# First loads in order of need, edge tables made by GpSimd in the first node steps, and bias products of two edge tiles issued together

**Profiler page.** One profiled execution on the slowest core, in us unless ns is written; L12 is line 12 of the kernel. 1 busy time (PEld: TensorE's weight loads), 2 busy tenths in 40 slices (PEclk: granted clock), 3 DMA queues, 4 the chain that ended last, 5 costly groups with the idle time before them and its releaser, 6 DMA issues. The chain is left out here.

```text
span 2187.9 us, 41203 instructions
## 1 busy us (share of the span) xinstructions
PE 2038.2 (93%) x9823; PEld 1437.6 (66%) x9823; DVE 2049.7 (94%) x6456; ACT 1769.8 (81%) x4576; POOL 1423.8 (65%) x1747
## 2 busy tenths in 40 slices
PE   2999999999999999999997999999999999999991
PEld 1777777777777767777764666666666666666661
DVE  6899999999999999999996799999999999999986
ACT  2999999999999999999986566767666676667662
POOL 1556656656566565665886577777777777777734
PEclk9999999999999999999998999999999999999995
DMA  4499999999999999999997323333333333333311
GB/s 145 123 274 279 280 268 280 278 282 272 279 276 277 273 272 277 280 275 277 300 282 181 117 86 110 109 110 105 104 104 110 111 106 107 98 111 107 111 60 48
DMA packets 124231, 412.66 MB, mean 189 GB/s; under 512 B 22056, under 2 KB 23638, under 8 KB 124130
## 3 DMA queue, kind: packets, MB, share of 16 engines
q0 software_dynamic: 56592, 177.02, 37.6%
q1 hardware_dynamic: 67538, 234.61, 28.3%
HBM read 259.34 MB, written 155.48 MB: 190 GB/s over the span
## 5 line engine op out<-in xcount | busy, mean ns | idle before, releaser
L1377 PE MATMUL y_ps<-wd_sb,hTe 128*128 128x257 f32 x3136 | 791.5, 395 | 0.0
L1377 PEld LDWEIGHTS y_ps<-wd_sb,hTe 128*128 128x128 f32 x3136 | 567.0, 191 | 149.9 <-issue 84.2
L1164 ACT ACTIVATE xn<-xt,xbias,rsqrt 128x256 f32<-128x256 f32 x784 | 406.6, 589 | 34.3 <-DVE xbias L580 29.5
L428 POOL TENSOR_TENSOR rsqrt<-rsqrt,nhalf 128x8 f32<-128x8 f32 (+1 forms) x200 | 328.5, 1643 | 15.6
L426 POOL TENSOR_TENSOR rsqrt<-moments,guard 128x8 f32<-128x8 f32 (+1 forms) x200 | 43.6, 218 | 416.5 <-DVE moments L571 412.8
L1202 ACT ACTIVATE prodT<-y_ps 128x256 f32<-128x256 f32 x784 | 287.6, 371 | 11.7 <-PE y_ps L1377 11.7
L562 DVE BATCH_NORM_STATS2 xstats<-xt 128x6 f32<-128x256 f32 x784 | 274.4, 414 | 9.6 <-DMA xt<-in_x 9.6
L530 POOL DMA_INDIRECT out_rows<-ut,idx_b x197 | 248.6, 1262 | 53.0 <-issue 53.0
L1267 ACT COPY vs<-y_ps 128x528 f32<-128x528 f32 x197 | 117.5, 596 | 188.2 <-PE y_ps L1449 117.0
L660 DVE TENSOR_TENSOR wy<-y_ps,lns_bc 128x514 f32<-128x514 f32 x392 | 248.3, 675 | 11.6 <-ACT prodT L1202 11.6
L500 POOL DMA_INDIRECT xt<-in_x,idx_b x197 | 215.3, 1093 | 59.6 <-issue 58.2
(11 more groups left out here) (187 smaller groups left out, 3939.1 us busy)
## 6 DMA issues: line engine op xcount, KB each, us to landing
xt<-in_x SPq DMA_DIRECT2D x196, 512.0 KB, 6.7
ut<-in_x POOLq DMA_DIRECT2D x100, 512.0 KB, 7.2
out_rows<-ut SPq DMA_DIRECT2D x100, 512.0 KB, 6.0
vs<-in_x POOLq DMA_DIRECT2D x96, 512.0 KB, 6.8
out_rows<-vs SPq DMA_DIRECT2D x96, 512.0 KB, 5.6
states<-acc SPq DMA_DIRECT2D x49, 536.0 KB, 3.4
xt<-in_x,idx_b POOLq DMA_INDIRECT x197, 2.9
out_rows<-ut,idx_b POOLq DMA_INDIRECT x197, 2.5
```

Of the source, the lines that this page charges most:

```text
L428: nc.gpsimd.tensor_tensor(rsqrt2[:, b, lo:hi], rsqrt2[:, b, lo:hi], nhalf[:, lo:hi], ALU.pow).then_inc(rsqrt_ready, 1)
L1164: last = nc.scalar.activation(xn[:, b, r * F:(r + 1) * F], xt[:, j % XS, r * F:(r + 1) * F], ACT.Identity, bias=xbias[:, b, r:r + 1], scal ...
L1377: last = nc.tensor.matmul(y_ps[:, r, 0:F + 1], hT[:, b, (C * r + c) * P:(C * r + c + 1) * P], wd_sb[:, c, :], start=False, stop=(c == C - 1))
```

**Starting point.**

- median of 3 runs: 2186.9 us (2186.42 to 2188.48)
- profiled execution, its own time: 2190.24 us
- its span: 2187.9 us
- busy over the span: PE 93%, PEld 66%, DVE 94%, ACT 81%, POOL 65%
- mean DMA rate: 189 GB/s

**Computes.**

```python
h = jnp.maximum(_layernorm(x, axis=-1), 0.0)
q = (h @ Wq + bq).reshape(n, H, D); k = (h @ Wk + bk).reshape(n, H, D); v = (h @ Wv + bv).reshape(n, H, D)
score = jnp.einsum('ehd,ehd->eh', q[src], k[dst]) / np.sqrt(D)
m = jax.ops.segment_max(score, dst, num_segments=n)
a = jnp.exp(score - m[dst])
sa = a / jax.ops.segment_sum(a, dst, num_segments=n)[dst]
rst = jax.ops.segment_sum(v[src] * sa[..., None], dst, num_segments=n).reshape(n, HD)
skip = h @ Wskip + bskip
gate = sigmoid(concatenate([skip, rst, skip - rst], axis=-1) @ Wg + bg)
rst = gate * skip + (1.0 - gate) * rst
rst = layernorm(rst) * ln_scale + ln_bias
out = x + where(rst > 0, rst, prelu_alpha * rst)
```

**Patch.**

1. SyncE loads what the node weights need first (`w_skip`, gate rows, three vectors), then `x` blocks 2 to 4, then the value weights and remaining vectors, and the query and key weights last, each group under its own semaphore. `x_bias` of blocks 0 and 1 moves ahead of VectorE's wait.
2. The edge lists are loaded from GpSimd's queue. The edge tables are made by GpSimd, in seven parts: part 0 and 1 before its loop, parts 2 to 6 at its steps 1 to 5. Comparisons of keys become a subtraction and a max-and-add; the transposes on TensorE that spread the end keys and flags become a store to DRAM and a broadcast load. VectorE drops those operations from its setup (lines 736 to 771 and 788 to 796) and keeps three small ones after its node loop.
3. In the edge stage the bias products of two tiles are issued together, between the query and the key products; their scores have two places, one in each bank, and are copied by ScalarE in two parts.

```diff
-        fix_cont = sb("fix_cont", [P, 2, H])
+        fix_cont = sb("fix_cont", [P, 2])
+        key_row = sb("key_row", [P, P])
...
-        score_ps = vs_ps[:, 1, 0, HV:HV + R * H].rearrange("p (r h) -> p r h", h=H)
+        score_ps = [vs_ps[:, m, 1, HV:HV + 2 * R].rearrange("p (r h) -> p r h", h=2) for m in range(2)]
+        end_flags = nc.dram_tensor("end_flags", [P, 2], fp32, kind="Internal").ap()
+        end_keys = nc.dram_tensor("end_keys", [P, 1], fp32, kind="Internal").ap()
...
-        NLOAD = 7 + 6 * C
+        NLOAD = 4 + C
+        late_loaded = sem("late_weights_loaded")
+        NLATE = 3 + C
+        edge_loaded = sem("edge_weights_loaded")
+        NEDGE = 4 * C
...
+            for c in range(C):
+                sp.dma_start(wskip_sb[:, c, 0:F], w_skip[c * P:(c + 1) * P, :]).then_inc(loaded, 16)
             sp.dma_start(gate_rows[:, :, :], w_gate.rearrange("(o a f) c -> o (a f c)", o=1, a=3).to_broadcast([P, 3 * F])).then_inc(loaded, 16)
+            for row, vec, n in ((bskip_bc, b_skip, F), (bgate_bc, b_gate, 1), (lns_bc, ln_scale, F)):
+                sp.dma_start(row[:, 0:n], vec.rearrange("(o f) -> o f", o=1).to_broadcast([P, n])).then_inc(loaded, 16)
+            for k in range(2, AHEAD):
+                sp.dma_start(xt[:, k, :], block_rows(x, k)).then_inc(x_loaded[k], 16)
             for c in range(C):
-                for w_sb, w in ((wskip_sb[:, c, 0:F], w_skip), (wq_sb[:, c, :], w_q), (wk_sb[:, c, :], w_k)):
-                    sp.dma_start(w_sb, w[c * P:(c + 1) * P, :]).then_inc(loaded, 16)
-                sp.dma_start(wv_sb[:, c, :, 0:D], w_v[c * P:(c + 1) * P, :].rearrange("p (h d) -> p h d", h=H)).then_inc(loaded, 16)
-            for row, vec, n in ((bskip_bc, b_skip, F), (bv_bc, b_v, F), (lns_bc, ln_scale, F), (lnb_bc, ln_bias, F),
-                                (alpha_bc, prelu_alpha, 1), (bgate_bc, b_gate, 1)):
-                sp.dma_start(row[:, 0:n], vec.rearrange("(o f) -> o f", o=1).to_broadcast([P, n])).then_inc(loaded, 16)
+                sp.dma_start(wv_sb[:, c, :, 0:D], w_v[c * P:(c + 1) * P, :].rearrange("p (h d) -> p h d", h=H)).then_inc(late_loaded, 16)
+            for row, vec, n in ((bv_bc, b_v, F), (lnb_bc, ln_bias, F), (alpha_bc, prelu_alpha, 1)):
+                sp.dma_start(row[:, 0:n], vec.rearrange("(o f) -> o f", o=1).to_broadcast([P, n])).then_inc(late_loaded, 16)
+            for c in range(C):
+                for w_sb, w in ((wq_sb[:, c, :], w_q), (wk_sb[:, c, :], w_k)):
+                    sp.dma_start(w_sb, w[c * P:(c + 1) * P, :]).then_inc(edge_loaded, 16)
             for col, vec in ((bq_col, b_q), (bk_col, b_k)):
                 for c in range(C):
-                    sp.dma_start(col[:, c:c + 1], vec[c * P:(c + 1) * P].rearrange("(p o) -> p o", o=1)).then_inc(loaded, 16)
+                    sp.dma_start(col[:, c:c + 1], vec[c * P:(c + 1) * P].rearrange("(p o) -> p o", o=1)).then_inc(edge_loaded, 16)
...
-            sp.wait_ge(table_step, 1)
...
-            for k in range(2, AHEAD):
-                sp.dma_start(xt[:, k, :], block_rows(x, k)).then_inc(x_loaded[k], 16)
             steady(sp, step, 0, BLOCKS + 5)
...
+                if isinstance(k, int) and 1 <= k <= 5:
+                    edge_tables(k + 1)
...
+            table_count = [0]
+
+            def chain(ins):
+                table_count[0] += 1
+                ins.then_inc(table_step, 1)
+                pool.wait_ge(table_step, table_count[0])
+
+            def same_key(out, lower, upper):
+
+                chain(nc.gpsimd.tensor_tensor(out, lower, upper, ALU.subtract))
+                chain(nc.gpsimd.tensor_scalar(out, out, -1.0, 1.0, ALU.max, ALU.add))
+
+            def edge_tables(part):
+
+                key = nat_f[:, 0, 1:TP + 1]
+                first_key, before_key, last_key = nat_f[:, 0, 1:2], nat_f[:, 0, 0:1], nat_f[:, 0, TP:TP + 1]
+                eq_next, in_head, cont, row = (nat_f[:, n, 0:TP] for n in range(1, 5))
+                all_head = in_head[:, TP - 1:TP]
+                cont_g = cont.rearrange("p (g r) -> p g r", r=R)
+                tiles = rows_idx[:, 0:G, :].rearrange("p g (n r) -> p g n r", n=3)
+                if part == 0:
+                    chain(nc.gpsimd.memset(meta[:, :, 0:SEQ + 1], -BIG))
+                    chain(nc.gpsimd.memset(meta[:, G, SEQ + 1:META], 0.0))
+                    chain(nc.gpsimd.memset(fix_mask[:, :], -BIG))
+                    chain(nc.gpsimd.memset(rows_idx[:, G, 0:R], 0))
+                    chain(nc.gpsimd.memset(rows_idx[:, G, 2 * R:3 * R], int(SKIP_ROW)))
+                    pool.wait_ge(edges_loaded, 16 * 7)
+                    chain(nc.gpsimd.tensor_copy(nat_f[:, 0, 0:TP + 2], nat[:, 1, 0:TP + 2]))
+                    same_key(in_head, first_key.to_broadcast([P, TP]), key)
+                    same_key(fix_cont[:, 0:1], before_key, first_key)
+                    chain(nc.gpsimd.tensor_copy(fix_cont[:, 1:2], all_head))
+                if part == 1:
+                    same_key(eq_next, key, nat_f[:, 0, 2:TP + 2])
+                    same_key(cont, nat_f[:, 0, 0:TP], key)
+                    chain(nc.gpsimd.memset(cont[:, 0:1], 0.0))
+                if part == 2:
+                    pool.dma_start(end_keys[:, :], first_key).then_inc(ends_stored, 16)
+                    pool.dma_start(end_flags[:, :], fix_cont[:, :]).then_inc(ends_stored, 16)
+                    chain(nc.gpsimd.tensor_tensor(row, eq_next, in_head, ALU.add))
+                if part == 3:
+                    pool.wait_ge(ends_stored, 32)
+                    pool.dma_start(fix_seq[:, :], end_flags.rearrange("(o p) s -> o (p s)", o=1).to_broadcast([H, 2 * P])).then_inc(ends_loaded, 16)
+                    pool.dma_start(key_row[:, :], end_keys.rearrange("(o p) s -> o (p s)", o=1).to_broadcast([P, P])).then_inc(ends_loaded, 16)
+                    chain(nc.gpsimd.tensor_scalar(row, row, SKIP_ROW, None, ALU.mult))
+                    chain(nc.gpsimd.tensor_tensor(row, row, key, ALU.add))
+                if part == 4:
+                    chain(nc.gpsimd.tensor_copy(tiles[:, :, 0, :], nat[:, 0, 0:TP].rearrange("p (g r) -> p g r", r=R)))
+                    chain(nc.gpsimd.tensor_scalar(tiles[:, :, 1, :], key.rearrange("p (g r) -> p g r", r=R), float(N - 1), None, ALU.min))
+                    chain(nc.gpsimd.tensor_copy(tiles[:, :, 2, :], row.rearrange("p (g r) -> p g r", r=R)))
+                    chain(nc.gpsimd.tensor_copy(rows_idx[:, G, R:2 * R], first_key.to_broadcast([P, R])))
+                    chain(nc.gpsimd.tensor_tensor(fix_keys[:, 0:1], all_head, eq_next[:, TP - 1:TP], ALU.mult))
+                    chain(nc.gpsimd.tensor_scalar(fix_keys[:, 0:1], fix_keys[:, 0:1], SKIP_ROW, None, ALU.mult))
+                    chain(nc.gpsimd.tensor_tensor(fix_keys[:, 0:1], fix_keys[:, 0:1], first_key, ALU.add))
+                if part == 5:
+                    chain(nc.gpsimd.tensor_copy(rows_idx[:, G, 2 * R:2 * R + 1], fix_keys[:, 0:1]))
+                    chain(nc.gpsimd.tensor_scalar(fix_keys[:, 2:3], all_head, -1.0, 1.0, ALU.mult, ALU.add))
+                    for h in range(H):
+                        chain(nc.gpsimd.tensor_scalar(meta[:, 0:G, h * (R + 1) + 1:(h + 1) * (R + 1)], cont_g, 1.0, BIG, ALU.subtract, ALU.mult))
+                    chain(nc.gpsimd.tensor_copy(meta[:, 0:G, SEQ + 1:META], cont_g))
+                if part == 6:
+                    pool.wait_ge(ends_loaded, 32)
+                    chain(nc.gpsimd.tensor_scalar(fix_mask[:, 0:2 * P], fix_seq[:, :], 1.0, BIG, ALU.subtract, ALU.mult))
+                    chain(nc.gpsimd.tensor_scalar(fix_same[:, 0, :], key_row[:, :], first_key, None, ALU.is_equal))
+                    nc.gpsimd.tensor_scalar(fix_same[:, 1, :], key_row[:, :], last_key, fix_keys[:, 2:3], ALU.is_equal, ALU.mult).then_inc(table_ready, 1)
+
+            for k in range(2):
                 pool.wait_ge(xmv_ready, k + 1)
-                if k == 2:
-                    pool.wait_ge(xn_ready, 1)
                 rsqrts(k, k % 2, 0, R)
+            for n, vec, at in ((0, src, 0), (1, dst, 1)):
+                pool.dma_start(nat[0:FULL, n, at:at + TP], vec[0:FULL * TP].rearrange("(p m) -> p m", m=TP)).then_inc(edges_loaded, 16)
+                pool.dma_start(nat[FULL:FULL + 1, n, at:at + LEFT], vec[FULL * TP:E].rearrange("(p m) -> p m", p=1)).then_inc(edges_loaded, 16)
+            ends = dst[0:FULL * TP].rearrange("(p m) -> p m", m=TP)
+            pool.dma_start(nat[1:FULL + 1, 1, 0:1], ends[:, TP - 1:TP], allow_slow_non_contiguous=True).then_inc(edges_loaded, 16)
+            pool.dma_start(nat[0:FULL - 1, 1, TP + 1:TP + 2], ends[1:FULL, 0:1], allow_slow_non_contiguous=True).then_inc(edges_loaded, 16)
+            pool.dma_start(nat[FULL - 1:FULL, 1, TP + 1:TP + 2], dst[FULL * TP:FULL * TP + 1].rearrange("(p m) -> p m", p=1)).then_inc(edges_loaded, 16)
+            edge_tables(0)
+            pool.wait_ge(xmv_ready, 3)
+            pool.wait_ge(xn_ready, 1)
```

(120 more changed lines are left out.)

**Predicted.** The prediction took the kernel as bound in sequence by VectorE's setup, a full node stage, then TensorE in the edge stage. It summed 2186.9 - 21 + 5 - 15 to about 2156 us, range 2142 to 2171.

**After the run.** The kernel now needs 1.2% less time.

| | before | after |
|---|---|---|
| median | 2187.3 us (4 runs, 2186.42 to 2188.48) | 2160.43 us (4 runs, 2158.63 to 2162.5) |
| profiled execution, its span | 2187.9 us | 2157.7 us |
| busy, PE / DVE / ACT / POOL | 93 / 94 / 81 / 65% | 93 / 95 / 82 / 68% |

The ratio is 0.9875, with a 95% interval of 0.9861 to 0.9889: 26.9 us less.

A forecast was written before the change was run, and what follows sets the result against it.

The forecast's parts named there:

- 21 us gained in the setup: VectorE's setup: it enters its node loop about 21 us earlier, near 31 us, all of it on the path.
- 5 given back by GpSimd: Node loop steps 1 to 5: the tables add work on GpSimd, whose roots VectorE needs within the step; 5 us lost.
- 15 gained in the edge stage: Edge stage, limited by TensorE: 0.3 us saved a step in 49 steps, about 15 us.
- The tables (8.1 us): VectorE's setup: the edge tables, which held it from 32.20 to 40.29, leave it, 8.1 us.
- the masks (1.8): End of VectorE's setup: the masks leave it, some 1.8 us more.
- the wait for x block 2 (3.8): VectorE's setup: the wait for block 2, which stood behind the slow edge loads, goes, about 3.5 us.
- the wait for the first weights: Start of VectorE's setup: the wait ends near 8.5 us instead of VectorE beginning at 16.10, about 7.5 us saved.
- 0.3 us a step: Edge stage, TensorE: saving per step from two packs and a wait gone, over 49 steps.
- 0.1 to 0.2 us for each of two packs: Edge stage, TensorE: issuing two bias pairs in one pack saves about 0.1 to 0.2 us, two packs a step.
- the 0.17: Edge stage, TensorE: one bias pair in a step waits 0.17 us for ScalarE's copy, and that wait goes.
- The way it could have gone wrong: Edge stage: the pack delays kT for VectorE, 0.5 us a step, 25 us; with node stage 5 us worse, about 2196 us.

**Why the prediction was right, and which of its terms were not.**

The forecast was 2156 us, in a range of 2142 to 2171, as the sum of three terms: 21 us gained in the setup, 5 given back by GpSimd, 15 gained in the edge stage. The time is 2160.43 us, 26.9 less than before (ratio 0.9875, 0.9861 to 0.9889) where 31 was forecast. The direction held for all three terms, and so did the mechanism of the first two; in the third, one of the savings that I named does not exist. The sizes erred against each other: the setup gave 4.0 us less than forecast, GpSimd's work took 3.3 more, the edge stage gave 4.2 more. That the sum came within 4.4 us is in part luck.

**Main cause.** Two gains of like size and one loss. VectorE enters the node loop 17.0 us earlier (at 34.57 us instead of 51.60) and leads by 17.9 at its block 3; 8.3 us of that are lost by block 7 to GpSimd's table work; and the edge stage is 19.2 us shorter (934.5 us instead of 953.7) because four bias products go in one pack. Behind that stage 1.0 us is lost. The traces' remaining 2.3 us are a slower execution of the kernel before. With the same table work cut into 13 small parts the kernel took 2151.22 us (ratio 0.9827) and kept its lead of 18 us; with the packs split into pairs again it took 2181.85 us (ratio 0.9968), 20 us more than the changed kernel.

**The setup, said to give 21 us: it gave 17.0.** The tables (8.1 us), the masks (1.8) and the wait for x block 2 (3.8) left VectorE as read from the profile; its remaining setup ran some 0.6 us longer beside GpSimd's work. The mis-sized part is the wait for the first weights: I put its end near 8.5 us; it ended at 12.15, a gain of 3.95 us and not 7.5. I had counted the bytes that are needed and not those queued right behind them. With blocks 2 to 4 held back until the first weights had landed, VectorE began at 9.33, in one execution; with them queued, at 12.15, 10.81 and 10.57 in three. Even with the weights in place 8.5 was out of reach: until 9.24 VectorE was held by the work on blocks 0 and 1 that the change puts ahead of the wait, 1.36 us of it a wait for GpSimd.

**GpSimd's tables, said to take back 5 us: they took 8.3.** The reason stood in the forecast, that VectorE needs GpSimd's roots (`rsqrt`) within the step, and VectorE did wait for them, at longest 3.27 us; the size did not. In the profile before, GpSimd was busy 61.76 of 100 us, about 3.5 of each 5.64 us step, which leaves some 2.2 us; a part of up to 5 us in one step does not fit, and what is over is lost for good, as VectorE and ScalarE are busy 99.6 and 99.4 of those 100 us. I also had no row for a tensor_scalar on GpSimd. It measured 0.75 to 1.42 us on 128x196 elements, where VectorE's single operations on the same tile took 0.36; the two-input subtraction took 0.50 to 0.56, and a plain cast 0.35. The Trainium skill, "GPSIMD Engine Reference", section 4.1 "Engine selection", puts two-input operations at about twice VectorE's time and one-input ones at roughly line rate. Here a two-input operation took about 1.5 times VectorE's. Of those with one input the cast agrees (0.35 against 0.36), but tensor_scalar does not: the same operation on the same data took 0.75 against 0.36, and the max-and-add 0.89 to 1.00. For this case the measurement decides.

Another 2.66 us went into GpSimd's wait for its own 1 KB store of end flags, issued at 46.60 us and awaited until 54.29, in a stretch where the DMA engines were nearly idle (a busy share of 0.02 from 46 to 54 us). The Trainium skill, "DMA: Bandwidth & Descriptors", section "Anatomy of one DMA — SWDGE (gpsimd) path", gives a fixed cost of about 2 us per transfer; by that the store would have been back near 49 us, by my estimate, before GpSimd began to wait at 51.63. It took 7.1 us to land. With the load that needs it moved one step further on, that wait was gone.

**The edge stage, said to give 15 us: it gave 19.2.** I foresaw 0.3 us a step; the steady step went from 19.42 to 18.93 us, 0.49. The parts that I named, 0.1 to 0.2 us for each of two packs and 0.17 for a wait, add up to 0.37 to 0.57; to take 0.3 had no reason. And the 0.17 was wrongly named. The time ahead of a bias pair, which the profile puts down to ScalarE's copy, is not a wait for it: ahead of another pair the same 0.17 stands with "issue" as its cause. The copy that ends just before (1619.16 to 1619.76) is that of tile 0, while the pair, of tile 1, waits for copies of the step before, the last of which had ended by 1614.1, over five us earlier. The 0.17 is part of the price of going from the long products to the pair and back. That price also lies outside the pair: 0.10 us more after the transposes ahead of it (0.97 against 0.87) and 0.10 us more on the value products behind it (0.99 against 0.89). A pack drops one such excursion out of two.

Over the steps from 1300 to 1900 us the 0.49 are these: the bias products themselves gave 0.20 (1.30 to 1.10), the transposes 0.19, the value products 0.33 and the score products 0.07, and the query and key products, between which the packs now stand, took back 0.30. Whether the price comes from the data type, float32 against bf16, or from the short shape of 3 rows, no run separates. With the waits and score banks of the change kept, and only the pairs parted again, the stage was 2.4 us longer than before the change, so nothing of the gain is due to the waits or to the banks.

The stage gained 19.2 us and not 49 times 0.49, 24 us: in three steps the packs waited for ScalarE's copies, 3.7 us in all, which the pairs did not before; that accounts for most of the 4.8 us between the two.

**The way it could have gone wrong** was that the pack between the query and key products delays the keys on which VectorE waits, 0.5 us a step. The keys do come later, as ScalarE's waits for their products grew from 42.9 us to 70.9 between 1300 and 1900 us. But VectorE had room for it: its wait for the keys fell from 36.7 us to 28.3 over the stage. The time given for that way, 2196 us, left out the 5 us more for the tables that it named; with them it is 2201.

**What stays open.** The edge part of the change alone gained 15.1 us over the kernel before, and its edge stage 13.1, six less than in the full change. There VectorE waited 27.2 us in 21 times for gathered source rows, against 3.9 us once in the changed kernel. The gathers are GpSimd's. In the kernel before it waited for VectorE ahead of its scatters in nearly every step, about 0.4 to 0.6 us; in both kernels with packs it has this wait once or not at all between 1300 and 2000 us, so it has hardly any margin left. In the edge part alone its indirect transfers also grew, from 1.17 us each up to 1650 us to 1.25 from 1700 on, in the changed kernel from 1.17 to 1.20. But why it falls behind in one kernel and not in the other, with the same instructions in that stage, no run here tells. A small shift of the start is not it: with the start of the stage 6.8 us earlier, and with it 0.5 later, the stage took 934.3 and 934.2 us. In the edge part alone it starts 9.2 us later, which was not tried with the whole change.

**What to carry to other kernels.**

Work moved from a full engine to one with idle time is free only as far as it fits into that engine's idle time of each single step: read the idle time per step, cut the work to it, and leave a step or two between a store and the load that needs it. Where a few small products of another type and shape stand between long ones, count the excursions and not the products, with what the neighbours lose at either side. For first loads, what is queued behind them counts as well as what stands ahead.

**What the runs showed that I had not expected.**

- A 1 KB store issued by GpSimd, two floats on each of 128 partitions, took 7.1 us to land with the DMA engines nearly idle, and 6.9 to 7.0 in three other runs; one of half the size took 5.6.
- An earlier start can be worth nothing: the loop entered 1.75 us earlier reached block 7 only 0.2 us earlier, as GpSimd set the pace until then.
- The indirect transfers that GpSimd issues took longer wherever the edge step was shorter: on average 1.14 us each in the kernel before (553.7 us for 486) and 1.18 in the changed one (594.1 us for 503). With its idle time ahead of the scatters gone as well, the engine that issues them comes close to setting the step; that it does so in the changed kernel is not shown.
